# Node work moved inside the select stages, projections three tiles deep, row statistics and experts' scores taken in earlier stages

## The diff under test

In the select stages `finish` of a tile moves from behind the next period's first `pick` to behind the fourth `pick` of its own period, `begin` (the making of `kx`) from behind the third `pick` to behind the second, the keys and values (`make`) and `total` go behind the second set on TensorE, and the transposes behind the third; a tile's work now spans three periods. One unrolled `table_stage` with three buffers for normalized and transposed tiles replaces the two looped projection stages. The combine stage takes `bn_stats` of each finished tile, so norm1 only combines them. The final stage normalizes each finished tile, transposes it and takes the experts' scores; norm2 and that part of the routing stage are gone.

```diff
 def norm_stage(nc, net, name, counted=False):
+        b["six"] = net.six
-                with dve.Fori(0, TILES // 7) as it:
+                if not counted:
+                    with dve.Fori(0, TILES // 7) as it:
...
 # select_stage, ScalarE
-                    if before:
-                        values(it)
+                    if level >= 2:
+                        values(it - 1)
                     high(it, 2)
+                    if level >= 1:
+                        turned_x(it)
                     high(it, 3)
-                    turned_x(it + 1)
...
 # select_stage, TensorE, behind set q
-                def side(it, q, before):
-                    if q == 0:
-                        if before:
-                            total(it)
-                        wait(net, pe, s["xn"], it + 1)
-                        turned(pe, net, TR, sd["xn"], 2).then_inc(s["tr"], 1)
-                    if q == 1:
-                        wait(net, pe, s["xnT"], it + 1)
-                        for k in range(2):
-                            ins = pe.matmul(KV[:, :], xnT2[:, k, :], wkv[:, k, :], start=(k == 0), stop=(first and k == 1))
-                        if not first:
-                            ins = pe.matmul(KV[:, :], net.const("ones")[0:1, :], b["bkv"][0:1, :], start=False, stop=True)
-                        ins.then_inc(s["kv"], 1)
+                def make(n):
+                    wait(net, pe, s["xnT"], n)
+                    ...
+                    ins.then_inc(s["kv"], 1)
+                def side(it, q, level):
+                    if q == 1 and level >= 1:
+                        if level >= 2:
+                            total(it - 1)
+                        make(it)
+                    if q == 2:
+                        wait(net, pe, s["xn"], it + 1)
+                        turned(pe, net, TR, sd["xn"], 2).then_inc(s["tr"], 1)
...
 # select_stage, VectorE, behind pick(it, q)
+                def begin(n, later):
+                    wait(net, dve, s["kv"], n)
+                    if later:
+                        wait(net, dve, s["sum"], n - 1)
+                    ...                                   # kx from KV, then s["kx"]
-                def side(it, q, before):
+                def side(it, q, level):
                     if q == 0:
-                        if before:
-                            finish(it)
                         dve.tensor_scalar(sd["xn"], ...).then_inc(s["xn"], 1)
-                    if q == 2:
-                        wait(net, dve, s["kv"], it + 1)
-                        if before:
-                            wait(net, dve, s["sum"], it)
-                        ...
+                    if q == 1 and level >= 1:
+                        begin(it, level >= 2)
+                    if q == 3 and level >= 1:
+                        finish(it)
...
 # combine_stage, end of tail(t)
+                    dve.drain()
+                    dve.bn_stats(net.six[:, t, :], x1)
...
-def project_stage(nc, net):        # and project1_stage: loops of two tiles
+def table_stage(nc, net, name, layer):
+    keys = layer == 1
+        b = buffers(nc, c, name, w=[2, 264], wT=[2, D], al=[2, 8], xn=[3, D], xnT=[3, D], tab=[2, H, HW])
+        TR, TAB, KEYS = net.PS[0:3], net.PS[3:5], net.PS[5:7]
...
+            def _(dve):
+                def normed(t):
+                    if t >= 3:
+                        dve.wait_ge(s["tr"], t - 2)
+                    dve.tensor_scalar(b["xn"][:, t % 3, :], net.X[:, t, :], net.rstd[:, t:t + 1], net.shift[:, t:t + 1],
+                                      ALU.mult, ALU.add).then_inc(s["xn"], 1)
...
+                for t in range(TILES):
+                    if t + 3 < TILES:
+                        normed(t + 3)
+                    if keys:
+                        dve.wait_ge(s["keys"], t + 1)
+                        dve.scalar_tensor_tensor(b["top"][:, :], KEYS[t % 2][:, 0:D], ...).then_inc(s["k_used"], 1)
+                        dve.drain()
...
+            def _(act):
+                def across(t):
+                    act.wait_ge(s["tr"], t + 1)
+                    if t >= 3:
+                        act.wait_ge(s["keys" if keys else "mm"], t - 2)
+                    act.activation(b["xnT"][:, t % 3, :], TR[t % 3][:, 0:D], ACT.Copy).then_inc(s["xnT"], 1)
+                across(0)
+                across(1)
+                for t in range(TILES):
+                    if t + 2 < TILES:
+                        across(t + 2)
+                    act.wait_ge(s["mm"], t + 1)
+                    ...                                   # node_src, node_dst, tab, then s["tab_sb"]
+            def _(pe):
+                def turn(t):
+                    pe.wait_ge(s["xn"], t + 1)
+                    if t >= 3:
+                        pe.wait_ge(s["xnT"], t - 2)
+                    turned(pe, net, TR[t % 3], b["xn"][:, t % 3, :], 2).then_inc(s["tr"], 1)
+                for t in range(TILES):
+                    if t + 2 < TILES:
+                        turn(t + 2)
+                    pe.wait_ge(s["xnT"], t + 1)
+                    if t >= 2:
+                        pe.wait_ge(s["tab_sb"], t - 1)
+                    ins = products(pe, TAB[t % 2][:, 0:264], ...).then_inc(s["mm"], 1)
+                    if keys:
+                        if t >= 2:
+                            pe.wait_ge(s["k_used"], t - 1)
+                        ins = products(pe, KEYS[t % 2][:, 0:D], ...)
+                        ins.then_inc(s["keys"], 1)
...
 # final_stage; xall and SCORE are used by route_stage
+                    if holds(p - 1):                      # GpSimd
+                        pool.wait_ge(s["own_var"], p)
+                        pool.tensor_tensor(bw[w]["rs3"][:, :], bw[w]["var3"][:, :], net.const("mhalf"), ALU.pow).then_inc(s["own_rstd"], 1)
+                    if holds(p - 2):                      # TensorE, ahead of the transposes of h
+                        pe.wait_ge(s["own"], p - 1)
+                        turned(pe, net, TX, xall[:, p - 2, :], 2).then_inc(s["tr_y"], 1)
+                    if holds(p - 2):                      # TensorE, behind the products of f1
+                        pe.wait_ge(s["yT"], p - 1)
+                        products(pe, SCORE[:, (p - 2) * EXPERTS:(p - 1) * EXPERTS], ...).then_inc(s["score"], 1)
+                    if holds(p - 2):                      # ScalarE, between tanh and hT
+                        act.wait_ge(s["tr_y"], p - 1)
+                        copy(b["yT"][:, :, :], TX[:, 0:D]).then_inc(s["yT"], 1)
+                    if holds(p - 2):                      # VectorE
+                        dve.wait_ge(s["own_rstd"], p - 1)
+                        dve.tensor_scalar(xall[:, p - 2, :], net.X[:, p - 2, :], full(p, "mv3")[:, 0:1], full(p, "rs3"), ALU.subtract, ALU.mult).then_inc(s["own"], 1)
                         dve.scalar_tensor_tensor(net.X[:, z, :], b["cen"][:, :], full(z, "rs2"), net.X[:, z, :], ALU.mult, ALU.add)
+                        dve.drain()
+                        dve.bn_stats(b["six"][:, :], net.X[:, z, :])
+                        dve.drain()
+                        dve.bn_aggr(full(z, "mv3"), b["six"][:, :])
+                        dve.drain()
+                        dve.tensor_scalar(full(z, "var3"), full(z, "mv3")[:, 1:2], LN_EPS, None, ALU.add).then_inc(s["own_var"], 1)
...
-                  lambda nc, net: norm_stage(nc, net, "norm2"), route_stage, expert_stage, sum_stage]
+                  route_stage, expert_stage, sum_stage]
```

More of the change, by code:

```diff
@@ L163, in _ @@
             def _(dve):
-                with dve.Fori(0, TILES // 7) as it:
-                    for k in range(7):
-                        t = it * 7 + k
-                        dve.bn_stats(rows(b["six"][:, bass.ds(t, 1), :]), rows(net.X[:, bass.ds(t, 1), :]))
+                if not counted:
+                    with dve.Fori(0, TILES // 7) as it:
+                        for k in range(7):
+                            t = it * 7 + k
+                            dve.bn_stats(rows(b["six"][:, bass.ds(t, 1), :]), rows(net.X[:, bass.ds(t, 1), :]))
                 dve.drain()
@@ L188, in _ @@
                                    ALU.pow).then_inc(s["rstd"], 1)
-def project_stage(nc, net):
[L193 to L253, removed]
-                    for k in range(2):
[L255 to L275, removed]
@@ L278, in take_table @@
[L278 to L302, removed]
@@ L469, in turned_x, with body @@
                     act.activation(sd["xnT"], TR[:, 0:D], ACT.Copy).then_inc(s["xnT"], 1)
-                def body(it, before):
+                def body(it, level):
                     high(it, 0)
                     high(it, 1)
-                    if before:
-                        values(it)
+                    if level >= 2:
+                        values(it - 1)
                     high(it, 2)
+                    if level >= 1:
+                        turned_x(it)
```

(202 more changed lines are left out.)

81 lines of the change are left out of this document (34 added, 47 removed).

## The program it belongs to

```python
xn = _layernorm(x)                                     # rows of x
x = x + _L0_gnn_ref(xn, src, dst, ...) + _L0_mix_ref(xn[None], ...)[0]
x = x + _L0_ffn_ref(_layernorm(x)[None], ...)[0]
xn = _layernorm(x)
x = x + _L1_gnn_ref(xn, edge_index, edge_weight, node_vec, ...) + _L1_mix_ref(xn[None], ...)[0]
x = x + _L1_ffn_ref(_layernorm(x)[None], ...)[0]
# _L0_gnn_ref, and _L1_gnn_ref much the same:
ft = einsum('nd,hdo->hno', features, W_fc)             # the table that the edges gather
a1, a2 = ft @ W_al, ft @ W_ar                          # one number a node and head
z = leaky_relu(a1[dst] + a2[src])                      # the select stage picks a2[src]
# _L0_mix_ref: K = elu(x @ Wk) + 1, v = x @ Wv, KV = sum over nodes of K v
# _L1_mix_ref: sm = softmax over nodes of x @ Wk, lam = sum over nodes of sm v
# _L1_ffn_ref: gate_scores = x @ Wg + bg, the best 2 of 8 experts a node
```

## The kernel as it stood

| what | value |
|---|---|
| time, median of 3 runs | 9807.2 us (9791.36 to 9811.78) |
| the profiled execution, its own time | 9802.57 us |
| its span | 9800.8 us |
| granted TensorE clock, mean | 0.836 of full |
| TensorE, VectorE, ScalarE, GpSimd busy | 71, 63, 51, 43% of the span |
| first projection, first to last normalized tile (L225) | 58.8 to 178.1 us |
| first select, about 264 to 1250 us | TensorE 789.49 us busy, VectorE 728.06 |
| combine stage, about 3650 to 4262 us | TensorE 521.56 us busy, VectorE 434.04 |
| second select with the sort's end, 4590 to 5500 us | TensorE 673.31 us busy, VectorE 566.33 |
| final stage, 8270 to 8990 us with norm2's begin | TensorE 515.06 us busy, VectorE 487.74 |
| routing's tiles, 8990 to 9026 us of them | TensorE 31.83 us busy in 143 matmuls, clock 0.50 |

### Profiler output for the unedited kernel

One profiled execution on the slowest core, in us unless ns is written; L12 is line 12 of the kernel. 1 busy time (PEld: TensorE's weight loads), 2 busy tenths in 40 slices (PEclk: granted clock), 3 DMA queues, 4 the chain that ended last, 5 costly groups with the idle time before them and its releaser, 6 DMA issues. The chain is left out here.

```text
span 9800.8 us, 164617 instructions
## 1 busy us (share of the span) xinstructions
PE 6933.3 (71%) x43325; PEld 5090.6 (52%) x43326; DVE 6204.0 (63%) x13200; ACT 4969.3 (51%) x15752; POOL 4252.6 (43%) x4224
## 2 busy tenths in 40 slices
PE   3787824777777778974777367887887886777294
PEld 2677723555555556853666334444444442556294
DVE  1777765777667766742666767777777785775122
ACT  3444404666666663321555277887887882221031
POOL 0210045777777772002100067777777773331303
PEclk7888857988888888876999778898888896987597
DMA  3421125444444441003211133333333331000365
GB/s 92 111 62 48 51 32 120 112 112 112 113 112 113 112 110 52 27 22 80 60 60 60 52 108 98 95 98 99 95 97 98 95 101 53 11 11 4 112 212 168
DMA packets 490397, 827.82 MB, mean 84 GB/s; under 512 B 156320, under 2 KB 290175, under 8 KB 489000
## 3 DMA queue, kind: packets, MB, share of 16 engines
q0 software_dynamic: 184672, 495.03, 19.0%
q1 hardware_dynamic: 276680, 300.84, 10.6%
q10 hardware_dynamic: 28576, 27.53, 0.8%
HBM read 717.47 MB, written 107.25 MB: 84 GB/s over the span
## 5 line engine op out<-in xcount | busy, mean ns | idle before, releaser
L1881 POOL DMA_INDIRECT agg_got<-table,step_src x1664 | 1751.4, 1053 | 684.6 <-issue 468.6
L1144 POOL DMA_INDIRECT agg_got<-table,step_src x1664 | 1621.8, 975 | 523.5 <-issue 422.1
L1900 ACT ACTIVATE agg_wx<-agg_got,edge 128x65 f32<-128x65 f32 x6656 | 1638.2, 336 | 157.2 <-DMA agg_got<-table,step_src 143.9
L1162 ACT ACTIVATE agg_wx<-agg_got,edge 128x65 f32<-128x65 f32 x4992 | 1255.0, 336 | 782.2 <-DMA agg_got<-table,step_src 716.1
L1210 PE MATMUL pair<-agg_wx,agg_hot 128*128 128x260 f32 x3328 | 1049.9, 450 | 453.5 <-ACT agg_wx L1162 292.2
L2097 PE MATMUL pair<-agg_wx,agg_hot 128*128 128x260 f32 x3328 | 1047.2, 445 | 410.5 <-ACT agg_wx L1900 221.8
L2097 PEld LDWEIGHTS pair<-agg_wx,agg_hot 128*128 128x128 f32 x3328 | 656.7, 213 | 915.8 <-ACT agg_wx L1900 553.3
L549 PEld LDWEIGHTS pair<-select_tab,select_hot 128*128 128x128 bf16 x18816 | 982.6, 104 | 139.0 <-issue 114.5
L549 PE MATMUL pair<-select_tab,select_hot 128*128 128x100 bf16 x18816 | 1009.4, 218 | 61.1 <-DVE select_hot L621 58.5
L1210 PEld LDWEIGHTS pair<-agg_wx,agg_hot 128*128 128x128 f32 x3328 | 679.0, 220 | 676.4 <-ACT agg_wx L1162 455.9
L635 DVE TENSOR_TENSOR select_prod<-pair,select_mask 128x800 f32<-128x800 f32 x392 | 387.0, 987 | 502.9 <-PE pair L549 502.9
(11 more groups left out here) (537 smaller groups left out, 12288.6 us busy)
## 6 DMA issues: line engine op xcount, KB each, us to landing
select_low<-lo_row SPq DMA_DIRECT2D x392, 256.0 KB
exp_w<-in_e_w SPq DMA_DIRECT2D x105, 512.0 KB, 3.3
agg_got<-table,step_src POOLq DMA_INDIRECT x3328, 2.8
slot_x<-zeros ACTq DMA_DIRECT2D x1, 13440.0 KB, 68.3
exp_x<-slot_x SPq DMA_DIRECT2D x105, 128.0 KB
slot_y<-exp_y ACTq DMA_DIRECT2D x105, 128.0 KB, 2.5
table<-proj_t_tab SPq DMA_DIRECT2D x50, 130.0 KB, 1.9
agg<-start_rec SPq DMA_DIRECT2D x2, 3136.0 KB, 11.0
```

Source lines behind the costliest of these rows:

```text
L1144: pool.indirect_dma_start(rows(b["got"][:, step % U, :, :]), None, net.table, bass.IndirectOffsetOnAxis(ap=net.step_src[:, step:step + 1], ...
L1162: ins = act.activation(b["wx"][:, q % RING, i, h, :], b["got"][:, (2 * q + i) % U, h, :], ACT.Copy, scale=net.edge[:, bass.ds((it * PAIRS ...
L1881: pool.indirect_dma_start(rows(b["got"][:, step % U, :, :]), None, net.table, bass.IndirectOffsetOnAxis(ap=net.step_src[:, step:step + 1], ...
L1900: ins = act.activation(b["wx"][:, m % RING, i, h, :], b["got"][:, (2 * m + i) % U, h, :], ACT.Copy, scale=net.edge[:, bass.ds((j * SHARE * ...
```

## On the chip

Faster: a run takes 6.7% less time than it did.

The changed kernel takes 9152.53 us (median of 4 runs, 9142.49 to 9160.71) against 9802.06 us, a ratio of 0.9335 with a 95% interval of 0.9322 to 0.9347: 650 us less.

A forecast was written before the change was run, and what follows sets the result against it. With the standstill gone, VectorE's work was to bind the first select and TensorE's the second. Terms -165 -125 -80 -35 -131 +60 +5 sum to about -470 us: 9340 us, range 9230 to 9470.

The forecast's parts named there:

- the standstill: Select stages: TensorE waits 3.78 us for `finish` once a period of four sets, then runs a set at 4.01 us.
- floors of 16.8 and 15 us a period: First select bound by VectorE at about 16.8 us, second by TensorE at 15; savings 165 and 125 us.
- The projections: Second projection: tiles turned two ahead fill gaps and raise the clock, 80 us; first loses table loads and waits, 35 us.
- The final stage: Final stage: VectorE, nearly its limit there, gets about 1.3 us more work a tile, costing 60 us.
- norm2 and the scores: After the final stage: norm2 goes, about 36 us, and the routing's 392 matmuls, 95 us; together -131 us.
- The combine stage: Combine stage: the statistics moved there cost what norm1 saves; plus 5 us.
- The way to slower: Selects: `begin` in `make`'s set keeps both engines waiting, two more slow sets a period; 9955 us, slower 0.03.

## Looking back

### Why the forecast had the direction and missed the range

**The main cause.** In the select stages TensorE stood still once a period of four sets. `total`, which adds a tile to the sum, needs `finish`, the tile's last step on VectorE, and VectorE issued `finish` only behind the next period's first `pick`. The waits came to 200 us in the first select and 142 us in the second. In the first, the set behind each standstill ran at the clock's lower level, 4.01 us instead of 2.3, and VectorE waited for it; in the second that happened, for at least a part of the set, in 13 of 48 periods. With `finish` issued a set earlier the standstill and these slow sets were gone. The kernel before with the new select stages alone went from 9802.93 to 9371.47 us, two thirds of the 650, and 404 us of that lie in the two selects. With `finish` and `total` back at their old places the changed kernel took 9464.28 us, 312 more than with the full change; with only `total` put back, 9136.97. So the earlier `finish` is enough. Whether the later `total` would have been enough without it was not run.

**The select stages: the standstill was right, its worth too small.** The forecast named this standstill, 3.78 us, and the slow set behind it. It placed `total` behind the fourth set; it stood behind the next period's first, which changes no number. It then took 165 us for the first select and 125 for the second, from floors of 16.8 and 15 us a period. Measured: 235 and 168, at periods of 15.55 and 14.03. For the first, the step from 20.48 to 16.8 is 3.7 us a period and not the 3.4 it reckoned with, so its own floor gave 177 us. In that floor VectorE's work, taken as 14.9 us a period, was raised by nearly 2 us for drains; in the trace after VectorE is busy 746 of 791 us, so waits of all kinds are below 1 us a period. In the second, TensorE's work was taken as it was, 673 us or 13.7 a period, and raised to 15; the work fell to 637 us as the slow sets went, and all of TensorE's idle time is 51 us, 1.0 a period. **This is the step that failed: both floors were padded for waits that weren't shown, and the second was read from a profile in which the stall itself had made the work look longer.** It is 113 us of the 180 by which the saving, 650 us, was larger than the forecast 470.

In the first select TensorE's work fell from 823 to 713 us with the same matmuls, 110 of the 235 us; with `finish` and `total` back at their old places it was 777. The Trainium skill, "TensorE: Matmul & The Clock Gate", section "HAM oscillation — how this bites in real kernels", describes a matmul loop whose wait for a transfer recurs with each tile: the clock falls each time, and the next tile starts at the lower level. The first select before agrees, with a slow set behind each of its standstills; the second agrees in part, with 35 of 48 sets behind a standstill of 2.96 us still at 2.3 us.

**The projections: 80 and 35 us forecast, 108 and 62 measured.** For the second the forecast was tiles turned ahead and a higher clock; the clock went from 0.75 to 0.95 and TensorE's work from 209 to 140 us. But the mechanism was only part of it: unrolling the old order alone saved 44 us. For the first, the table loads and waits were named and undersized. Unrolling alone saved 50 us: TensorE's wait for the copies behind the loads fell from 42.4 to 10.4 us, and its work by 19 us as the clock rose from 0.82 to 1.00. A load took 1283 ns in the mean of 23. The Trainium skill, "ScalarE: Activation LUTs", section "What ACT_TABLE_LOAD costs", puts the load itself at about 1283 ns, and this trace agrees.

**What was added.** The final stage was forecast at +60 and came to +51. VectorE's busy time there rose by 55 us and its idle time fell by 3. The forecast called VectorE nearly the limit of that stage, but it was busy only 467 of 647 us before; that its idle time would stay was not worked out, so the near hit is in part luck. norm2 and the scores gave 115 of 131 us. The combine stage lost 34 us where norm1 saved 24: +10 for a forecast of +5. Its `bn_stats` and the drain before it raised VectorE's busy time by 21 us. The clock fell there too, from 0.89 to 0.84, but with the stage unchanged it was also 0.84 in the kernel before with nothing but its projection loops unrolled, where the stage took 515 us instead of 506. So 25 to 34 us are the cost of the moved statistics.

**What no step had.** The second aggregation stage, whose code is the same, was 30 us shorter. It took 2793 us in the kernel before and 2743 to 2764 in the changed kernel and in all four variants that were run, the one with nothing but unrolled projections too (2760); each kernel was traced once. So it follows neither the select nor any other part of the change that was named here. Why it differs was not tried and stays open.

**The way to slower** that the prediction held strongest had both engines wait as before, because `begin` now follows `make` in the same period. The wait is there, 0.86 us in the second select, but TensorE runs the next set meanwhile at 2.33 us, and the stage is 168 us shorter all the same. The wait is not free: with only `total` put back it was 0.48 us, and the period was 0.37 us shorter.

### What to carry to other kernels

When two engines hand a side task to and fro inside a loop, look for the one hand-over that is issued too late in its engine's program. Here issuing `finish` one set earlier was worth 327 us with its consumer at the old place, and moving the consumer later on top of that gained nothing more; the later consumer alone was not tried. When sizing what is left after such a stall is gone, take the work at the clock that the unstalled sets show, and take VectorE's drains at what the waits show, not by feel. A loop of few instructions can carry costs of its own, such as the table load in each turn of the first projection, so unroll first and reorder second when asking what a new order is worth.

### What the runs showed of the hardware that was not expected

TensorE's mean clock of 0.75 in the second projection came with TensorE busy 82% of the stretch; the waits there were short, 1.66 us before a pair of transposes. Unrolled, with the waits at 1.09 us, it was 0.84, and the same four instructions took 1.03 us in some turns and 1.89 to 1.91 in others; in the changed kernel, without that wait, it was 0.95. So this stretch looked busy and ran far below full clock.

In the first projection a loop whose only ScalarE function is a copy loaded its table in each of 23 turns of the window; the unrolled program shows none there. The loop of the second projection, with the same copies, loaded none; why the two differ was not tried.
